# Order of the first two transfers and length of the warm-up in a transformer layer on eight cores

**Profiler page.** How to read it: one execution, slowest core, us unless ns; L and a number is a source line. 1 busy time by engine, 2 the same in 40 slices (tenths; PEclk the granted TensorE clock), 3 DMA queues, 4 the chain that set the end, 5 groups by cost and what they waited for, 6 DMA issues and landing times.

```text
span 156.8 us, 3263 instructions; the slowest of 8 cores (155.5 to 156.8 us)
## 1 busy us (share of the span) xinstructions
PE 151.1 (96%) x957; PEld 138.9 (89%) x957; DVE 96.1 (61%) x217; ACT 94.0 (60%) x168; POOL 65.7 (42%) x51
## 2 busy tenths in 40 slices
PE   6889999999999999999999999999999999999993
PEld 6778988898998889988898898999999999999981
DVE  0235555982057720577259946699999999973331
ACT  3534655669285695856687165996888667622220
POOL 2111093399999599999999100000000000009000
PEclk9999999999999999999999999999999999999999
DMA  2999999999994000399995008999999200000000
GB/s 50 188 299 323 334 342 328 336 339 324 350 341 188 4 2 0 96 350 289 297 335 211 0 6 199 265 327 326 333 336 357 80 0 0 0 4 0 0 0 33
DMA packets 8048, 29.76 MB, mean 190 GB/s; under 512 B 992, under 2 KB 1504, under 8 KB 7520
## 3 DMA queue, kind: packets, MB, share of 16 engines
q1 hardware_dynamic: 7744, 29.30, 57.9%
q10 hardware_dynamic: 288, 0.26, 0.7%
HBM read 29.43 MB, written 0.13 MB: 189 GB/s over the span
## 4 chain that ended last, share of the span: by engine, by line
PE 89%; DMA 6%; DVE 1%; SPq 1%; issue 1%; POOL 0%; DVEq 0%; POOLq 0%
PE bank L1173 7%; PE bank L1182 7%; PE bank L1174 7%; PE bank L1219 6%; DMA x_rest<-x 6%; PE bank L921 5%; PE bank L919 5%; PE bank L920 5%; PE bank L1017 5%; PE bank L1016 5%; PE bank L1023 5%; PE bank L966 5%; PE bank L997 4%; PE bank L1039 3%; PE bank L950 3%; PE bank L1195 3%
## 5 line engine op out<-in xcount | busy, mean ns | idle before, releaser
L467 POOL TENSOR_TENSOR down<-down,gates 128x768 f32<-128x768 f32 x2 | 3.6, 1833 | 54.2 <-PE bank L1182 54.2
L692 DVE TENSOR_TENSOR gu_lo<-gu,we_hi 128x768 fp32r<-128x768 f32 x24 | 25.8, 1084 | 0.0
L538 ACT ACTIVATE we_hi<-gu 128x768 fp32r<-128x768 f32 x32 | 25.3, 848 | 0.0
L1173 PE MATMUL bank<-we_hi,h_hi 128*128 128x384 f32 x64 | 23.3, 364 | 0.0
L1174 PE MATMUL bank<-gu_lo,h_hi 128*128 128x384 f32 x64 | 21.6, 338 | 0.0
L877 DVE SCALAR_TENSOR_TENSOR hidden<-bank,routing,silu_g 128x96 f32<-128x96 f32 x64 | 15.7, 307 | 7.4 <-PE bank L1182 6.4
L397 POOL TENSOR_TENSOR probs<-probs,row_inv 128x512 f32<-128x512 f32 x16 | 16.3, 1045 | 4.7 <-DVE row_inv L715 4.6
L1182 PE MATMUL bank<-we_hi,h_lo 128*128 128x384 f32 x64 | 16.5, 338 | 0.0
L493 ACT ACTIVATE probs<-bank,neg_max 128x512 f32<-128x512 f32 x16 | 11.0, 687 | 7.5 <-DVE neg_max L710 7.5
L719 DVE TENSOR_TENSOR pt_lo<-bank,pt_hi 128x512 fp32r<-128x512 f32 x16 | 10.8, 688 | 7.5 <-ACT pt_hi L501 7.4
L419 POOL TENSOR_TENSOR gu_lo<-gu,we_hi 128x768 fp32r<-128x768 f32 x8 | 14.6, 1845 | 0.0
(11 more groups left out here) (139 smaller groups left out, 346.7 us busy)
## 6 DMA issues: line engine op xcount, KB each, us to landing
gu<-experts SPq DMA_DIRECT2D x16, 768.0 KB, 13.9
down<-experts SPq DMA_DIRECT2D x16, 384.0 KB, 13.8
wqk<-wqk SPq DMA_DIRECT2D x8, 512.0 KB, 10.2
wvo<-wvo SPq DMA_DIRECT2D x4, 1024.0 KB, 8.7
wmod_b<-wmod SPq DMA_DIRECT2D x1, 768.0 KB, 8.7
wmod_shift_a<-wmod SPq DMA_DIRECT2D x1, 256.0 KB, 5.6
wmod_scale_a<-wmod ACTq DMA_DIRECT2D x1, 256.0 KB, 5.8
x_rest<-x SPq DMA_DIRECT2D x1, 256.0 KB, 7.4
```

The lines of the kernel that those rows point to most:

```text
L538: nc.scalar.activation(we_hi[n % EARLY][:, part, :], gu[n % PLACES][:, part, :], ACT.Copy).then_inc(we_hi_done[part], 1)
L692: nc.vector.tensor_tensor(gu_lo[n % PLACES][:, part, :], gu[n % PLACES][:, part, :], we_hi[n % EARLY][:, part, :].bitcast(F32), ALU.subtra ...
L1173: nc.tensor.matmul(bank_cols, h2_hi[:, c, :], we_hi[n % EARLY][:, part, cols], start=(c == 0), stop=False)
```

**Starting point.**

| | before |
|---|---|
| time, median of 3 | 158.33 us (158.17 to 158.9) |
| the profiled execution's own time | 158.32 us |
| its span, slowest core (7) | 156.8 us |
| spans of cores 0 to 7 | 155.5, 156.6, 155.6, 156.3, 156.0, 156.6, 156.2, 156.8 us |
| TensorE busy | 151.1 us (96%) |
| VectorE, ScalarE, GpSimd busy | 61%, 60%, 42% |
| granted TensorE clock, cores 0 to 7 | 1.000, on core 4 0.998 |

**Task.**

```python
mod = (_silu(L0_c) @ L0_wmod).reshape(L0_c.shape[0], 6, 1, -1)
sa, ca, ga, sb, cb, gb = (mod[:, 0], mod[:, 1], mod[:, 2], mod[:, 3], mod[:, 4], mod[:, 5])
h = _layernorm(x, axis=-1) * (1 + ca) + sa
x = x + ga * _L0_attn_ref(h, L0_attn_Wqkv, L0_attn_Wout)     # q, k, v of h; softmax(q k / sqrt(128)) v; Wout
h = _layernorm(x, axis=-1) * (1 + cb) + sb
x = x + gb * _L0_ffn_ref(h, ...)                             # top 8 of 64 experts, silu(gate) * up, down
```

**Patch.** The two first transfers of the load queue change places: the shift weights (256 KB) go first and the own tokens (128 KB) second. The warm-up has 11 products in place of 14. Everything else stays.

```diff
-WARM, WARM_QUERY = 14, 5
+WARM, WARM_QUERY = 11, 5
@@
+            load_wmod(wmod_shift_a[:], SHIFT_A, SHIFT_A, wmod_shift_loaded)
             sp.dma_start(x_own[:], x_in[:, 0:DIM]).then_inc(x_own_loaded, 16)
-            load_wmod(wmod_shift_a[:], SHIFT_A, SHIFT_A, wmod_shift_loaded)
             sp.dma_start(x_rest[:, 0:KT - 2, :].rearrange("p t d -> p (t d)"),
                          x_in[:, DIM:(KT - 1) * DIM]).then_inc(x_mid_loaded, 16)
             load_wq(0)
```

**Estimate beforehand.** TensorE, busy 96% once attention runs, sets the end, so only the start of the first projection and key product counts. The slowest core's sum is 0, about 0.2 us less if a load-queue hole fills: 158.1 us, range 157.3 to 159.1.

**After the run.** New time over old: 1.008, so slower.

The changed kernel took 160.67 us, median of 23 executions (158.65 to 162.45), against 158.53 us (158.17 to 160.72, 23 executions) for the kernel before: 2.1 us more by the medians. The ratio of the comparison is 1.008, with a 95% interval of 1.0058 to 1.0102.

What follows compares the result with a forecast made beforehand.

Steps and rivals of the forecast that it cites:

- What bounds the start: Ahead of the first projection: all earlier work stays inside its waiting; on core 7 it waited 0.68 us for query weights.
- Cores 0 and 2 gain some 0.5 us: Start of the projection on cores 0 and 2: shift weights set it there, so some 0.5 us gained, but neither is slowest.
- 0.2 us less from a filled hole in the load queue: Load queue at 4.5 to 5.0 us (12 GB/s): about 0.2 us less on the slowest core if the hole fills.
- Own tokens later by 2 to 3 us, normalised at 8 to 9 us: Own tokens, first read at 3.90 us: may come 2 to 3 us later, normalisation ending near 8 to 9 us.
- Shift columns at the end of the warm-up: Shift columns, beginning at 7.23 us after 0.68 us of waiting: with shift weights first, could begin when the warm-up ends.
- Three products fewer are worth 0.4 us: Warm-up: three products fewer, six records at 7 per half microsecond, end it about 0.4 us earlier.
- A sum of 0 on the slowest core: Core 7, the slowest: the change sums to 0 there, since projection and key product wait for transfers behind the swapped pair.
- The way to slower: Projection at the low pace after less warm-up and longer gaps: 1.5 us more, 159.8 us; slower by over 0.5% 0.18.

**Why the prediction was wrong.**

The main cause of the outcome: with three warm-up products fewer, TensorE's pace drops to the lower level (1.2 GHz) on some of the eight cores around its early waits, so that their first projection begins 1 to 2 us later. With the shorter warm-up alone there was a second form: on four cores of one execution the pace had not risen when the warm-up ended and did not rise until after 14 us, and the projection began 2 to 3 us later; in the changed kernel no core at full clock had a span over 157.5 us, so nothing points to this form there. With the shorter warm-up alone the kernel took 160.72 us and with the swapped transfers alone 158.52 us, against 158.61 us for the kernel before. The changed kernel with six products put between the shift and the scale columns took 158.50 us.

The Trainium skill, page "TensorE: Matmul & The Clock Gate", section "Part 1: The HAM clock gate", says that "the default state is throttled, and activity releases the throttle", and that the moment varies with the phase of a window that runs freely. The traces agree: every core started at 4 to 5 product records per half microsecond and rose to 7, before the change anywhere from 4.5 us (core 0) to about 7 us (core 5). That is a wider spread than the half microsecond either way that the Trainium skill gives there.

Point by point:

- **What bounds the start (held in size where pace held).** The prediction said that whatever comes ahead of the first projection stays inside its wait for query weights and key tokens. On the seven cores that kept their pace after the change it began on average at 11.04 us, against 10.86 us on the eight before, and cores at full clock had spans of 156.1 us on average, as before (156.2). But on four of the seven it waited for no query weights: the own tokens, late by then, set its start.
- **Cores 0 and 2 gain some 0.5 us (failed).** They began the projection at 10.70 and 10.96 us, against 10.19 and 10.34 us before. The reading behind it was also incomplete: before the change core 2's shift columns waited for nothing but the end of the warm-up, and cores 4 and 6 too began the projection without waiting for query weights. The forecast of 0.2 us less from a filled hole in the load queue brought nothing that can be seen: the hole on core 7 was smaller (96 GB/s in place of 12) and its span 156.1 us.
- **Own tokens later by 2 to 3 us, normalised at 8 to 9 us (nearly held).** First read at 6.26 to 7.40 us in place of 3.60 to 4.08, on cores 0 and 3 by 3.4 us later; normalisation started at 8.05 to 9.20 us. It cost nothing at the end, as forecast: with the swapped transfers alone they came as late and the time was that of before.
- **Shift columns at the end of the warm-up (held), and harmless (failed).** They began at 5.5 to 6.3 us. But the scale weights come on the other queue and landed only for a start at 7.1 to 8.0 us. The sum had no term for them, though the trace of the kernel before had it: issued at 1.50 us and 5.8 us on the way on core 7, they landed at about 7.3 us. The wait moved from ahead of the shift columns to ahead of the scale columns and grew from at most 0.68 us to as much as 1.38 us.
- **Three products fewer are worth 0.4 us (the step that failed).** That took them at the high pace, as on core 7 of before, and as nothing but time removed. At the low pace the six records are about 0.7 us, and the warm-up ended 0.8 us earlier on average (6.08 against 6.86 us). What the sum left out is that these products keep TensorE busy until its pace has risen and its weights are there. With the shorter warm-up alone four of eight cores ended it without a rise and stayed at the low pace, two of them after waits of only 0.52 and 0.64 us. In the changed kernel's trace cores 4 and 7 too ended it without a rise, but had no wait between it and the rise, which came during the columns, and their spans were 156.3 and 156.1 us; there the loss was a fall, on core 6, after a gap of 1.30 us.
- **A sum of 0 on the slowest core (failed).** It followed core 7, the slowest before. But the slowest core is whichever loses its pace in that execution. With a loss on 64 of 184 cores, 35%, an execution of eight almost never escapes; all 23 had one. The lighter loss (mean clock 0.989) cost 1.9 us of span (158.0 against 156.1), the heavier one (0.978) 3.4 us (159.5).
- **The way to slower (right in kind, wrong in place and in weight).** The prediction named a lost pace, priced it on the projection alone at 1.5 us, 159.8 us in all, and gave slower a chance of 0.18. That the measured 160.67 us is within 0.9 us of that price is partly luck. On core 6 the projection itself ran at full pace (1.95 us); what ran at the low pace stood ahead of it, the scale columns at 1.53 us in place of 1.08 and the five filler products at 2.29 us in place of 1.28. And 12 of the 23 executions had a core with the heavier loss. The prediction gave no reason for the low weight beyond one profiled execution in which gaps of up to 1.05 us had brought no fall. That was no margin: in 19 later executions of the kernel before, apart from one with four cores at clocks of 0.82 to 0.89, just one of 144 cores had lost its pace, and three products fewer were enough to make it one in three.

What stays open: what makes the granted clock fall, the gap itself or the amount of work before it. Two cores of one execution of the changed kernel had gaps of 1.66 and 1.63 us, and the first fell while the second did not; where one core falls cannot be told from its gap. The six products between shift and scale columns both closed the gap and added work. No core with the heavier loss was profiled, so how its 3.4 us are made up is not shown either.

**What to carry to other kernels.**

Warm-up products are not time to be saved when they run beside a transfer that TensorE waits for anyway: price them by the pace of the work behind them, on the core where that pace rises last. When one of two transfers that feed neighbouring groups is moved forward, look also where the transfer of the next group lands, since the wait moves to it. On eight cores a loss that hits one core in three hits nearly every execution, so read the spans and clocks of all cores over many executions, not the slowest core of one.

**What was unexpected of the hardware.**

- In the changed kernel the granted clock of core 6 fell to 0.50 at about 8.4 us, after an idle time of only 1.30 us that had five microseconds of unbroken products ahead of it, and came back at about 11.9 us. The Trainium skill, page "TensorE: Matmul & The Clock Gate", section "HAM oscillation — how this bites in real kernels", ties such falls to much longer idle gaps; these runs show them behind gaps of 1.2 to 1.7 us, and on one core behind gaps of 0.78 and 0.94 us, on cores that were busy in between, and not on each such core.
- The clock column can read 1.00 while the pace is the low one: from the first product on until the first rise, which with the shorter warm-up alone came after 14 us on a core whose span was 159.3 us at a mean clock of 1.000. The pace has to be read from the count of products per stretch or from the length of a group (1.94 us in place of 1.08).
- The moment of the rise differs by some 2.5 us between the cores of one execution of the kernel before (4.5 to about 7 us), which all began their products at 1.47 or 1.48 us.
